# Two buffers for the spread keys, and a shared space for the output product

### What does this kernel compute?

```python
# layer 1: attention of the nodes of one graph (12 heads of 32)
n = layernorm(x)
q, k, v = heads(n @ Wq + bq), heads(n @ Wk + bk), heads(n @ Wv + bv)
scores = einsum('bhqd,bhkd->bhqk', q, k) / sqrt(32) + beta * adj
probs = softmax(where(adj > 0, scores, -9e15))
x = x + merge(einsum('bhqk,bhkd->bhqd', probs, v))
# layer 2: the 10 lowest-scored tokens of a graph attend, the others mix
normed = ln(x); score = sigmoid(normed @ Wr + br)
attn_out = attention(normed)[chosen] @ Wo + bo
mix_out = (normed + score * pooled) @ Wm + bm
h = x + where(chosen, attn_out, mix_out)
out = h + gelu(ln(h) @ W1 + bf1) @ W2 + bf2
```

### What does the change do?

The buffer of the spread keys gets two halves, used in turn by even and odd tiles, each with its own semaphore. The keys of tiles 0 and 1 are sent one after the other, and those of tile t (2 and 3) when the scores of tile t-2 are done. To make room, the fp32 space of the output product is dropped: its result A lies in the first columns of space_u (which holds the low half of the chosen queries' blocks, qB), and the bias rows bm_bc lie in x1 at the start. The clearing of kB at the start covers both halves.

```diff
--- before.py
+++ after.py
@@ -106,7 +106,6 @@
         space_p = sb("space_p", [P, TILES * HEADS * NODES])
         space_u = sb("space_u", [P, 4 * HEADS * NODES], F16)
         space_g = sb("space_g", [P, 2, GROUP])
-        space_w = sb("space_w", [96, D])
 
 
         xin = sb("xin", [P, TILES, D])
@@ -126,7 +125,7 @@
         yT = space_t
         qT = space_q
         k_stage = space_k[:, :].bitcast(F16).rearrange("p (h c n) -> p h c n", h=2, c=KC)
-        kB = sb("kB", [P, 2 * KC, HQ, P], F16)
+        kB = sb("kB", [P, 2, 2 * KC, HQ, P], F16)
         v_stage = space_v[:, :, :].rearrange("p h (t w) -> p h t w", t=TILES)
         vB = sb("vB", [P, 2, 2, 2, 2 * VROW], F16)
         probs = [space_p[:, i * HEADS * NODES:(i + 1) * HEADS * NODES].rearrange("p (h n) -> p h n", n=NODES)
@@ -177,7 +176,7 @@
         p2T = [space_n[:, GB * NODES + h * GB * SROWS // 2:GB * NODES + (h + 1) * GB * SROWS // 2].bitcast(F16)
                .rearrange("p (b r) -> p b r", r=SROWS) for h in range(2)]
         ctxT = [sb(f"ctxT_{h}", [P, KC * SELN], F16) for h in ("hi", "lo")]
-        A = space_w[0:SELN, :]
+        A = space_u[0:SELN, 0:2 * D].bitcast(F32)
         A_lo = sb("A_lo", [SELN, D], F16)
         n2 = y
 
@@ -189,7 +188,7 @@
         gel = [space_g[:, i, :] for i in range(2)]
         hT = [sb(f"hT_{h}", [P, HC, GROUP], F16) for h in ("hi", "lo")]
 
-        bm_bc = space_w
+        bm_bc = x1[0:96, 0, :]
         setup_space = space_g[:, :, :].rearrange("p a b -> p (a b)")
         wr_bc = setup_space[:, 0:KC * P].rearrange("p (c k) -> p c k", c=KC)
         b1_bc = setup_space[:, KC * P:KC * (P + 96)].rearrange("p (c k) -> p c k", c=KC)
@@ -262,7 +261,7 @@
         names = """const_in params_in vec_ps setup_dve setup_pool w_in0 w_in1 w_in2 w_in3 w_in4
             w_hi w_lo w_lo_pool wr_hi wr_lo bias_ps v2_bias_set k2_bias_set q2_bias_set m_bias_set o_bias_set
             f1_bias_set rows_in bm_rows same_set ident_set
-            x_in adj_in_ stats1 norm1 y_ready t1_ps yT_hi yT_lo k_ps k_hi k_lo kB_in v_ps v_hi v_lo vB_in0 vB_in1
+            x_in adj_in_ stats1 norm1 y_ready t1_ps yT_hi yT_lo k_ps k_hi k_lo kB_in0 kB_in1 v_ps v_hi v_lo vB_in0 vB_in1
             q_ps q_hi q_lo mask0_set ones_set xbv_set qB_clear p2z_clear adj_used s_ps s_read p_shift p_exp
             pt_ps pt_hi pt_lo pv_ps att_ready
             x1_ready stats2 norm2 hid_ready nh_ready t2_ps nT_hi nT_lo v2_ps v2_hi v2_lo
@@ -433,9 +432,9 @@
 
                 for i in range(HQ):
                     q = slice(HD * i, HD * i + HD)
-                    sp.dma_start(kB[q, :, i, :],
+                    sp.dma_start(kB[q, t % 2, :, i, :],
                                  k_stage[q, :, :, t * P:(t + 1) * P].rearrange("p h c n -> p (h c) n"))\
-                      .then_inc(s["kB_in"], 16)
+                      .then_inc(s[f"kB_in{t % 2}"], 16)
 
             def spread_v(t):
 
@@ -454,11 +453,12 @@
             def both(g, feed, more):
                 sp.wait_ge(s["k_lo"], count(g, KC, KC))
                 spread_k(0)
+                spread_k(1)
                 first = isinstance(g, int) and g == 0
-                for t in range(1, TILES):
-                    if first and t >= 2:
+                for t in range(2, TILES):
+                    if first:
                         load_w(FFN_1 + t - 2)
-                    sp.wait_ge(s["s_ps"], count(g, TILES, t))
+                    sp.wait_ge(s["s_ps"], count(g, TILES, t - 1))
                     spread_k(t)
                 for t in range(2, TILES):
                     sp.wait_ge(s["pv_ps"], count(g, TILES, t - 1))
@@ -559,7 +559,7 @@
                 sum_columns(0)
 
                 pl.memset(vB[:, :, :, :, :], 0.0).then_inc(s["setup_pool"], 1)
-                pl.memset(kB[:, :, :, :], 0.0).then_inc(s["setup_pool"], 1)
+                pl.memset(kB[:, :, :, :, :], 0.0).then_inc(s["setup_pool"], 1)
                 pl.wait_ge(s["params_in"], PARAMS_IN)
                 add_bv(0)
 
@@ -1431,7 +1431,7 @@
                         pe.wait_ge(s["q_lo"], count(g, KC, KC))
                     if t >= 2:
                         pe.wait_ge(s["s_read"], count(g, TILES, t - 1))
-                    pe.wait_ge(s["kB_in"], count(g, 256, 64 * (t + 1)))
+                    pe.wait_ge(s[f"kB_in{t % 2}"], count(g, 128, 64 * (t // 2 + 1)))
                     for c in range(KC):
                         for n, (a, k) in enumerate(((0, 0), (0, 1), (1, 0))):
                             for b in range(2):
@@ -1439,7 +1439,7 @@
                                 tok = slice(t * P + b * NODES, t * P + (b + 1) * NODES)
                                 o = psum[b * NODES:(b + 1) * NODES, 2 + 2 * (t % 2) + c // 2,
                                          (c % 2) * 256:(c % 2) * 256 + 256]
-                                last = pe.matmul(o, qT[a][:, c, tok], kB[:, k * KC + c, :, own],
+                                last = pe.matmul(o, qT[a][:, c, tok], kB[:, t % 2, k * KC + c, :, own],
                                                  start=(n == 0), stop=(n == 2))
                     last.then_inc(s["s_ps"], 1)
```

### What does the profiler show before the change?

One profiled execution on the slowest core, in us unless ns is written; L12 is line 12 of the kernel. 1 busy time (PEld: TensorE's weight loads), 2 busy tenths in 40 slices (PEclk: granted clock), 3 DMA queues, 4 the chain that ended last, 5 costly groups with the idle time before them and its releaser, 6 DMA issues.

```text
span 1908.6 us, 39566 instructions
## 1 busy us (share of the span) xinstructions
PE 1819.2 (95%) x14801; PEld 1097.2 (57%) x14801; DVE 1146.1 (60%) x3191; ACT 919.2 (48%) x1665; POOL 727.5 (38%) x992
## 2 busy tenths in 40 slices
PE   6789999999999999999999999999999999999989
PEld 3464655656566565655656566565655656465554
DVE  6675765747566574765747566474766647566550
ACT  4435445454455545455454554545355454545522
POOL 3324434334342433435334342433434243343412
PEclk9779999999999999999999999999999999999999
DMA  5311111011110101111011111101111111111100
GB/s 168 76 48 26 38 29 40 21 27 35 32 38 23 40 15 31 38 31 37 23 27 33 31 38 25 39 18 27 38 35 34 27 22 33 31 38 26 22 14 17
DMA packets 124014, 66.12 MB, mean 35 GB/s; under 512 B 100667, under 2 KB 123797, under 8 KB 123797
## 3 DMA queue, kind: packets, MB, share of 16 engines
q1 hardware_dynamic: 123796, 63.20, 13.7%
HBM read 25.01 MB, written 12.58 MB: 20 GB/s over the span
## 4 chain that ended last, share of the span: by engine, by line
PE 61%; DVE 14%; DMA 6%; issue 6%; POOL 5%; SPq 5%; ACT 2%; POOLq 0%; DVEq 0%; ACTq 0%
PE psum L1276 33%; PE psum L1342 10%; DMA kB<-space_k 6%; SPq L436 5%; PE psum L1442 4%; PE psum L1569 4%; POOL x L577 3%; PE psum L1284 2%; POOL rstd L513 2%; PE psum L1558 2%; DVE bn L914 2%; PE psum L1611 1%; DVE space_g L1083 1%; PE psum L1602 1%; PE psum L1535 1%
## 5 line engine op out<-in xcount | busy, mean ns | idle before, releaser
L521 POOL TENSOR_TENSOR hT_lo<-space_g,hT_hi 128x512 f16<-128x512 f32 x192 | 221.8, 1155 | 404.7 <-ACT hT_hi L659 404.7
L1276 PE MATMUL psum<-space_n,w_hi 128*128 128x512 f16 x1152 | 345.5, 382 | 1.9 <-DVE space_n L935 1.6
L1342 PE MATMUL psum<-w_hi,hT_lo 128*128 128x384 f16 x768 | 252.0, 328 | 0.0
L1342 PE MATMUL psum<-w_lo,hT_hi 128*128 128x384 f16 x768 | 251.8, 328 | 0.0
L1342 PE MATMUL psum<-w_hi,hT_hi 128*128 128x384 f16 x768 | 251.5, 327 | 0.0
L658 ACT ACTIVATE space_g<-psum,vecs 128x512 f32<-128x512 f32 x192 | 131.9, 687 | 214.1 <-PE psum L1276 213.9
L513 POOL TENSOR_TENSOR rstd<-ve,minus_half 128x1 f32<-128x1 f32 (+1 forms) x192 | 115.9, 603 | 310.0 <-DVE neg_mean L923 307.9
L1276 PE MATMUL psum<-space_n,w_lo 128*128 128x512 f16 x576 | 219.3, 381 | 0.0
L1276 PEld LDWEIGHTS psum<-space_n,w_hi 128*128 128x128 f16 x1152 | 107.8, 98 | 138.0 <-issue 15.9
L998 DVE TENSOR_TENSOR space_p<-psum,mask 128x768 f32<-128x768 f32 x64 | 61.3, 958 | 175.3 <-PE psum L1442 175.3
L1008 DVE TENSOR_TENSOR space_u<-psum,space_u 128x768 f16<-128x768 f32 x64 | 60.8, 950 | 157.9 <-ACT space_u L719 157.9
(11 more groups left out here) (247 smaller groups left out, 4161.0 us busy)
## 6 DMA issues: line engine op xcount, KB each, us to landing
vB<-space_v SPq DMA_DIRECT2D x256, 49.5 KB, 2.0
xin<-x_dram SPq DMA_DIRECT2D x16, 768.0 KB, 5.4
kB<-space_k SPq DMA_DIRECT2D x256, 48.0 KB, 2.1
out_dram<-resid SPq DMA_DIRECT2D x64, 192.0 KB, 1.9
hT_hi<-L_ffn_W_dram SPq DMA_DIRECT2D x4, 576.0 KB, 4.0
adj_in<-adj_dram SPq DMA_DIRECT2D x16, 128.0 KB, 5.1
hT_lo<-L_ffn_W_dram SPq DMA_DIRECT2D x3, 576.0 KB, 4.0
hT_hi<-L_gnn_Wv_dram SPq DMA_DIRECT2D x1, 576.0 KB, 5.8
```

The source lines that it names most:

```text
L521: pl.tensor_tensor(hT[1][:, m, :], gel[m % 2][:, :], hT[0][:, m, :], ALU.subtract)\
L1276: last = pe.matmul(o, lhs(k, a), rhs(k, b), start=(n == 0), stop=(n == total_ - 1))
L1342: last = pe.matmul(bank(6 + t % 2, width=D), hT[a][:, m, t * P:(t + 1) * P], w_2[b][:, m, :], start=(n == 0), stop=(n == 3 * HC - 1))
```

### How fast was the old version?

| what | value |
|---|---|
| median of 3 runs | 1913.15 us (1912.78 to 1918.29) |
| the profiled execution's own time | 1910.75 us |
| its span | 1908.6 us |
| granted TensorE clock, mean | 0.981 of full speed |
| TensorE matmuls busy | 1819.2 us (95%) |
| TensorE weight loads busy | 1097.2 us (57%) |
| VectorE, ScalarE, GpSimd busy | 1146.1, 919.2, 727.5 us |
| transfers into kB | 256, of 48 KB, 2.1 us from issue to landing |
| chain that ended last | PE 61%, DVE 14%, DMA 6%, issue 6%, POOL 5%, SPq 5%, ACT 2% |

### What was predicted before the run?

The prediction took TensorE to bound the kernel, busy 1819.2 of 1908.6 us. From 1913 us it took 16 us for the later groups and 5 for the first: 1892 us, 8 in 10 between 1882 and 1902 us.

### Faster or slower?

New time over old: 0.9881, so faster.

The changed kernel takes 1892.22 us (median of 4 runs, 1889.91 to 1894.33) where the kernel before takes 1914.49 us on the same chip: a ratio of 0.9881, 95% interval 0.986 to 0.9901. The profiled execution took 1891.48 us.

A forecast was written before the change was run, and what follows sets the result against it.

The forecast's parts named there:

- The size in the later groups: Waits for keys behind tiles 1 to 3: 1.07 us saved a group, 16 us over fifteen groups carrying FFN blocks.
- The mechanism: Scores of later groups: one buffer's keys land late behind the FFN blocks; with two buffers all that wait should go.
- Nothing else holds the stretch back: Scores and FFN blocks: ScalarE, VectorE and GpSimd wait for TensorE there and won't hold it back; no size given.
- The way to the other side: Every group's start: tile 1's transfers delay tile 0's keys some 1.5 us, ending at about 1920 us; slower 0.03.
- The first group: No FFN blocks hide its transfers; they overlap a tile more but still outlast one: 5 us gained, estimate 2 to 9.
- The step that failed: Start of the kernel: the longer clearing of the key buffer touches no visible path; no cost was counted.
- The new places of the output product and of the bias rows: The output product's new place was said to touch no visible path, at no cost; the bias rows were not named.

### Why was the prediction right in its sum, and where a step failed?

The main cause. The kernel was bound by TensorE, and in fifteen of sixteen groups TensorE stopped three times for keys that were still on their way, because one buffer let them be sent only behind the scores of the tile before. The earlier sending into a second buffer took these stops away. Shown from three sides: with everything of the change kept and only the moment of sending put back the kernel took 1923.2 us instead of 1892.2 (before: 1915.9 on the same chip); with one buffer and a third FFN block ahead of tiles 1 to 3 to cover the transfers it took 1896.6 us; and with both the second buffer and the third block 1892.2 us, nothing more. By the spacing of the tiles' scores the stops cost 17.2 us before the change and 0.1 us after it.

- *The size in the later groups.* The prediction took 1.07 us a group (16 us in all) from ScalarE's waits in a single group. From the second group's scores to the end it measures 16.9 us. The mechanism was right, and so was reading the loss from an engine that waits for TensorE; that one group stood for fifteen was partly luck, as the stops come to 0.58 to 1.57 us in a group, 1.15 us on average, and the group that was read has 1.07. The waits that the profile lists ahead of the scores, 48.1 us in the later groups, overstate it nearly three times: one stop stands there under the weight load and under the matmul (1.2 and 0.7 us at tile 1 of the group that was read), and 0.48 us of the weight loads' wait is there at nearly every tile also when the keys have long landed.
- *Nothing else holds the stretch back.* Right: the tiles follow at 5.09 us, which is what TensorE needs for two blocks and the scores; over three tiles of the ninth group it is busy for all of 15.28 us.
- *The way to the other side*, that the transfers of tile 1 delay the keys of tile 0, did not come about: the first tile's waits are what they were (0.49 us instead of 0.46 in the second group), and in the groups behind it there is none.
- *The first group* was given 5 us (2 to 9). The scores themselves gained 7.1 us: the second tile's wait of 4.07 us went, the third's fell from 4.16 to 3.18 us and the fourth's from 4.16 to 2.84 us. The transfers still take longer than a tile, as was said: the profile puts the 2.84 us down to VectorE, but the read that the kernel asks for there had ended at 50.43 us, and the scores started at 53.34 us, right behind the last keys, which came behind a load of weights and landed 3.0 to 4.3 us after issue where others landed after 2.1. In the run with the clearing as fp32 words the same wait is put down to the keys, with 3.13 us. Of the 7.1 us only 2.8 us were kept at the end of the scores, and 2.3 us at the start of the second group's.
- *The step that failed*: "The longer clearing of the buffer at the start ... touch no path that I can see". It does. The clearing of kB on GpSimd went from 2.66 to 5.22 us, a VectorE operation that started 1.6 us into it did not end before it (3.60 us instead of 1.05), VectorE came 2.65 us late to the values that TensorE waits for, and TensorE stood 2.11 us for them. Six fp32 matmuls of a bias, in front of the scores, then ran 3.57 us instead of 2.15: the granted clock from 39.8 to 43.0 us was 0.50 of full speed, its lower level of 1.2 GHz, where it was 1.00 under them before. The first scores started 4.3 us late. The 2.65 us are shown to be the clearing's; the matmuls' 1.4 us came in all three traces with the long clearing, but also in one of four with a short one, so what brings them is open. With the clearing as fp32 words, half as many elements for the same bytes, it took 2.66 us, VectorE's operation 1.05 us, the scores started at 39.59 us instead of 43.81 and the second group's at 156.08 us (162.68 before the change), and the kernel took 1889.7 us instead of 1892.2, with ranges that overlap a little. Without the longer clearing, then, the first group gains 6.6 us by the traces, within the 2 to 9 us that were forecast.

That the sum came out so close is partly luck. By the traces the first group brought 2.3 us instead of 5, as this miss of some 4 us ate more than the scores' larger gain, and the later groups 16.9 us instead of 16: together 19.2 us, where 21 were forecast. The medians lie 22.3 us apart, and the interval of the ratio leaves 19 to 27 us.

The Trainium skill, "SBUF — State Buffer", section "Who interferes with whom", says that VectorE's second port pair is the only one GpSimd has, that whichever of the two takes it first holds it for its whole instruction, and that the other is blocked fully meanwhile, not slowed; a copy or a tensor_scalar can be an operation that needs it. The trace agrees: VectorE's tensor_scalar ends with the clearing in both kernels, to within 0.03 us.

The Trainium skill, "VectorE: DVE Perf Modes", section "Zero memsets can be issued as uint32 (trn2)", says of VectorE that a memset costs by elements whatever their type. Here it holds of GpSimd: 6144 fp16 elements took 5.22 us, the same bytes as 3072 fp32 elements 2.66 us.

The new places of the output product and of the bias rows cost and bring nothing that the medians show: with late sending and the short clearing, the rest of the change took 1917.6 us where the kernel before took 1916.7 on the same chip, a ratio of 1.0005 (0.9989 to 1.0021).

### What carries over to other kernels?

A buffer that is refilled only when its reader is done costs the time by which the transfer's issue and landing exceed the work put in between. A second buffer, or one more block of other work ahead of the reader, gave the same gain where such work exists (112.7 and 112.8 us from a later group to the next, 114.0 before), so the cheaper one is taken; the first group, which has none, gains from the buffer alone. How much is lost is read from an engine that waits for the stopped one, undisturbed tile against disturbed tile, and not from the sum of the waits listed; and a wait put down to one engine is held against what the kernel asks for at that place. A larger buffer has a larger clearing, and on GpSimd that can stop VectorE: clear in wider elements, here fp32 words for fp16.

### What was not expected of the hardware?

The transfers of tile 1 are slower than those of the other tiles. The DMA issues into kB in the sixth group of the kernel before, tile 1 and then tile 2 (issue time in ns, min/median/max; then us to landing):
```profile
L436 SPq DMA_DIRECT2D kB<-space_k x4: 586/606/1617, 620.3 to 622.2; - x4
...
DMA to landing us min/median/max: 2.0/2.8/3.2
```
```profile
L436 SPq DMA_DIRECT2D kB<-space_k x4: 586/606/607, 626.6 to 628.5; - x4
...
DMA to landing us min/median/max: 2.0/2.1/2.1
```
Tile 1 in the ninth group, whose ScalarE waits the prediction read:
```profile
L436 SPq DMA_DIRECT2D kB<-space_k x4: 585/605/607, 962.9 to 964.8; - x4
...
DMA to landing us min/median/max: 2.0/2.5/2.7
```
In the sixth group one of tile 1's four issues takes 1617 ns instead of 606, and they land after up to 3.2 us instead of 2.1. In thirteen of the fifteen later groups an issue of tile 1 takes 945 to 1752 ns; the ninth group has none, but there too the keys land after up to 2.7 us, 0.6 us later than those of tile 2. So it is the late landing that made tile 1 lose 0.78 us and the others 0.15 in that group. In the sixteenth group tile 1's keys land after 2.1 us, and it loses no more than the others. With the change the slow issue is still there, behind the first scores of a group (1542 ns in the sixth group), but now it falls on tile 2's keys, which have a whole tile to spare. What slows issue and landing was not tried.
